# Last stage's weights loaded and taken apart during the third layer, and the third layer's rows kept on chip only

## What was changed

The third `layer` gets the last stage's weights. SyncE loads `Wd1` as one piece and `Wd2` as four, each 128 x 1024, through three buffers `raw`: three pieces and the column of biases `bd1` at group 1, the other two at group 8. VectorE takes one piece apart (a copy to `hi`, a subtraction for `lo`) at the end of its steps 3, 5, 7, 9 and 11. The results stay in SBUF for `network_outputs`, which no longer loads these weights, takes nothing apart and has no waits for that; it loads three rows of biases and then its first `x1b` at once, and only GpSimd waits for the three. The third layer no longer stores its rows to `h_dram`, and its SyncE and VectorE streams have no loop: all steps are written out. The junk output `unread4` becomes bfloat16 in all layers, and the third layer's own weights and the column `bd1` are placed at the far end of SBUF.

```diff
@@ -1670,12 +1670,12 @@
                                         ALU.is_equal).then_inc(sel_done.sem, 1)
 
 
-def layer_weights(nc, ctx, number):
+def layer_weights(nc, ctx, number, side):
 
     w = Env()
 
     def sb(name, shape):
-        return ctx.enter_context(nc.sbuf_tensor(f"weights{number}_{name}", shape, F32))
+        return ctx.enter_context(nc.sbuf_tensor(f"weights{number}_{name}", shape, F32, side=side))
 
 ...
@@ -1696,13 +1696,28 @@
         sp.dma_start(to[:], of.partition_broadcast(P)).then_inc(weights_in, 16)
 
 
-def layer(nc, env, number, weights, h_dram):
+def output_weights(nc, ctx, column):
+
+    w = Env()
+
+    def sb(name, shape, dt=F32):
+        return ctx.enter_context(nc.sbuf_tensor(f"outputs_{name}", shape, dt))
+
+    w.wd1 = [sb(f"wd1_{n}", [P, KH, MID], F32R) for n in ("hi", "lo")]
+    w.wd2 = [sb(f"wd2_{n}", [P, KM, D], F32R) for n in ("hi", "lo")]
+    w.bd1_col = column[:]
+    return w
+
+
+def layer(nc, env, number, weights, h_dram, outputs=None, output_rows=None):
 
 
...
         R = 4
+        RAW = 3
+        APART = (3, 5, 7, 9, 11)
         wa, wb_whole, ba_col, bb_b, ng_b, nb_b = weights.wa, weights.wb, weights.ba_col, weights.bb_b, weights.ng_b, weights.nb_b
         wb = [sb(f"wb_{n}", [P, KH, HID], F32R) for n in ("hi", "lo")]
         means = sb("means", [P, KH + 1])
@@ -1710,7 +1725,8 @@
         aT = [sb(f"aT_{n}", [P, 2, KH, GROUP], F32R) for n in ("hi", "lo")]
         h_row = sb("h_row4", [P, R, SUB, HID])
         z = sb("z", [P, R, SUB, HID])
-        unread = sb("unread4", [P, SUB, HID])
+        raw = sb("raw", [P, RAW, KH * MID]) if outputs else None
+        unread = sb("unread4", [P, SUB, HID], BF16)
         square = sb("square4", [P, 2, SUB])
         rstd = sb("rstd4", [P, 2, SUB])
         a_ps = [ps(f"a_ps{i}", [P, GROUP]) for i in range(2)]
@@ -1718,6 +1734,9 @@
         zT_ps = [ps(f"zT_ps{i}", [P, GROUP]) for i in range(4)]
 
         split = sem("split4")
+        raw_in = [sem(f"raw_in{i}") for i in range(RAW)]
+        column_in = sem("column_in")
+        raw_apart = sem("raw_apart")
         h_in = [sem(f"h4_in{u}") for u in range(R)]
         h_out = sem("h4_out")
         a_done = done("a_done")
@@ -1737,8 +1756,22 @@
         T = GROUPS
         SPLITS = 8
 
+        def piece(i):
+
+            if i == 0:
+                return [w[:].rearrange("p k n -> p (k n)") for w in outputs.wd1]
+            return [w[:, i - 1, :] for w in outputs.wd2]
+
         @block.sync
         def _(sp):
+            def fetch(i):
+                if i >= RAW:
+                    sp.wait_ge(raw_apart, 2 * (i - RAW) + 2)
+                if i == 0:
+                    sp.dma_start(raw[:, 0, :].rearrange("p (k n) -> p k n", n=MID), output_rows[0].rearrange("(k p) n -> p k n", p=P)).then_inc(raw_in[0], 16)
+                else:
+                    sp.dma_start(raw[:, i % RAW, :], output_rows[1][(i - 1) * P:i * P, :]).then_inc(raw_in[i % RAW], 16)
+
             def rows(g):
                 return h_dram[bass.ds(g * GROUP, GROUP), :].rearrange("(s p) d -> p s d", p=P)
 
@@ -1747,12 +1780,25 @@
                     if inside(g - R, T):
                         sp.wait_ge(h_done.sem, h_done.after(g - R))
                     sp.dma_start(h_row[:, u], rows(g)).then_inc(h_in[u], 16)
-                if inside(g - 3, T):
+                if outputs and g == 1:
+                    for i in range(RAW):
+                        fetch(i)
+                    with nc.allow_non_contiguous_dma("a column of weights"):
+                        sp.dma_start(outputs.bd1_col, output_rows[2].rearrange("(k p) -> p k", p=P)).then_inc(column_in, 16)
+                if outputs and g == 8:
+                    for i in range(RAW, 1 + KM):
+                        fetch(i)
+                if not outputs and inside(g - 3, T):
                     sp.wait_ge(h_done.sem, h_done.after(g - 3))
                     sp.dma_start(rows(g - 3), env.rows[:, bass.ds((g - 3) * SUB, SUB), :]).then_inc(h_out, 16)
 
-            run(sp, T, R, 3, step)
-            sp.wait_ge(h_out, GROUPS * 16)
+            if outputs:
+                for g in range(T + 3):
+                    step(g, g % R, g // R)
+                sp.wait_ge(column_in, 16)
+            else:
+                run(sp, T, R, 3, step)
+                sp.wait_ge(h_out, GROUPS * 16)
 
         @block.tensor
         def _(pe):
@@ -1884,6 +1930,13 @@
             v.tensor_tensor(wb[1][:], wb_whole[:], wb[0][:].bitcast(F32), ALU.subtract).then_inc(split, 1)
             for m in range(KH):
                 rest_a(0, 0, m)
+
+            def take_apart(i):
+                hi, lo = piece(i)
+                dve.wait_ge(raw_in[i % RAW], i // RAW * 16 + 16)
+                v.tensor_copy(hi, raw[:, i % RAW, :]).then_inc(raw_apart, 1)
+                dve.wait_ge(raw_apart, 2 * i + 1)
+                v.tensor_tensor(lo, raw[:, i % RAW, :], hi.bitcast(F32), ALU.subtract).then_inc(raw_apart, 1)
 
             def plus(g, u, s):
                 t = g * SUB + s
@@ -1916,11 +1969,17 @@
                     dve.wait_ge(h_in[w], (q if u >= 2 else q - 1) * 16 + 16)
                     v.scalar_tensor_tensor(env.rows[:, bass.ds(k * SUB, SUB), :], z[:, w], 0.0, h_row[:, w], ALU.max,
                                            ALU.add).then_inc(h_done.sem, 1)
-
-            run(dve, T, R, 2, step, last=R)
-
-
-def network_outputs(nc, env, Wd1, bd1, Wd2, bd2, out_g, out_b, x1b_dram, out):
+                if outputs and g in APART:
+                    take_apart(APART.index(g))
+
+            if outputs:
+                for g in range(T + 2):
+                    step(g, g % R, g // R)
+            else:
+                run(dve, T, R, 2, step, last=R)
+
+
+def network_outputs(nc, env, weights, bd2, out_g, out_b, x1b_dram, out):
 
 
     with ExitStack() as ctx:
@@ -1928,11 +1987,9 @@
         sb, ps, sem, done = stage.sb, stage.ps, stage.sem, stage.done
         RO = 4
         RB = 2
-        wd1 = [sb(f"wd1_{n}", [P, KH, MID], F32R) for n in ("hi", "lo")]
-        wd2 = [sb(f"wd2_{n}", [P, KM, D], F32R) for n in ("hi", "lo")]
+        wd1, wd2, bd1_col = weights.wd1, weights.wd2, weights.bd1_col
         hT = [sb(f"hT_{n}", [P, 2, 2, KH, PAIR], F32R) for n in ("hi", "lo")]
         dT = [sb(f"dT_{n}", [P, 2, KM, GROUP], F32R) for n in ("hi", "lo")]
-        bd1_col = sb("bd1_col", [P, KM])
         g_b = sb("g_b", [P, D])
         bb_b = sb("bb_b", [P, D])
         x1b = sb("x1b", [P, RB, D])
@@ -1948,7 +2005,6 @@
         hT_ps = ps("hT_ps5", [P, 2, KH, PAIR])
 
         weights_in = sem("weights_in5")
-        split = sem("split5")
         bias_done = sem("bias_done5")
         x1b_in = [sem(f"x1b_in{u}") for u in range(RO)]
         out_done = [sem(f"out_done{u}") for u in range(RO)]
@@ -1971,8 +2027,7 @@
         block = ctx.enter_context(nc.Block())
         T = TILES
         U = 2 * SUB
-        LOADS = 6 * 16
-        WHOLE = 4
+        LOADS = 3 * 16
 
         def products(out, lhs, rhs, n_k):
 
@@ -1993,14 +2048,8 @@
         @block.sync
         def _(sp):
 
-            sp.dma_start(x1b[:].rearrange("p s d -> p (s d)")[:, 0:KH * MID], Wd1.rearrange("(k p) n -> p k n", p=P)).then_inc(weights_in, 16)
-            sp.dma_start(x1o[:], Wd2.rearrange("(k p) n -> p k n", p=P)).then_inc(weights_in, 16)
-            with nc.allow_non_contiguous_dma("a column of weights"):
-                sp.dma_start(bd1_col[:], bd1.rearrange("(k p) -> p k", p=P)).then_inc(weights_in, 16)
-            for to, of in ((x1b[:, 1, :], bd2), (g_b[:], out_g), (bb_b[:], out_b)):
+            for to, of in ((x1o[:, RO - 1, :], bd2), (bb_b[:], out_b), (g_b[:], out_g)):
                 sp.dma_start(to, of.partition_broadcast(P)).then_inc(weights_in, 16)
-            sp.wait_ge(split, WHOLE)
-            sp.wait_ge(bias_done, 1)
 
             def step(t, u, q):
                 if inside(t, T):
@@ -2024,9 +2073,8 @@
         @block.gpsimd
         def _(pool):
             pool.wait_ge(weights_in, LOADS)
-            nc.gpsimd.tensor_tensor(bb_b[:], bb_b[:], x1b[:, 1, :], ALU.subtract).then_inc(bias_done, 1)
+            nc.gpsimd.tensor_tensor(bb_b[:], bb_b[:], x1o[:, RO - 1, :], ALU.subtract).then_inc(bias_done, 1)
             pool.wait_ge(bias_done, 1)
-            pool.wait_ge(split, WHOLE)
 
             def step(t, u, q):
                 r = u % RO
@@ -2068,7 +2116,6 @@
 
             turn(0)
             turn(1)
-            pe.wait_ge(split, WHOLE)
             for m in range(KM):
                 first(0, 0, m)
 
@@ -2116,7 +2163,6 @@
                 nc.scalar.activation(rstd[:, i, c:c + 1], square[:, i, c:c + 1], ACT.Sqrt, bias=env.eps[:, 1:2],
                                      scale=1.0 / D).then_inc(sqrt_done[i].sem, 1)
 
-            act.wait_ge(weights_in, LOADS)
             part_h(0, 0)
             part_h(1, 1)
             for m in range(KM):
@@ -2146,13 +2192,6 @@
             v = nc.vector
             w_done.open(dve)
```

(19 more changed lines are left out.)

## The program it belongs to

```python
h = layernorm(x, ln_in_g, ln_in_b)
h = relu(h @ W1 + b1) @ W2 + b2                     # 256 features
for i in range(3):
    z = h + segment_sum(h[src], dst, num_segments=n)
    z = relu(z @ layer_Wa[i] + layer_ba[i]) @ layer_Wb[i] + layer_bb[i]
    h = h + relu(layernorm(z, layer_ng[i], layer_nb[i]))
delta = relu(h @ Wd1 + bd1) @ Wd2 + bd2             # 256 -> 512 -> 1024
y = layernorm(x + delta, out_g, out_b)
out = _layernorm(x + y)
```

## Baseline

| what | us |
|---|---|
| median of three runs (lowest to highest) | 3482.88 (3482.82 to 3483.78) |
| the profiled execution's own time | 3479.24 |
| its span in the trace | 3477.5 |
| TensorE, busy in the span | 2898.7 (83%) |
| VectorE, busy in the span | 2129.3 (61%) |
| ScalarE, busy in the span | 1752.8 (50%) |
| GpSimd, busy in the span | 1463.5 (42%) |

### Its profile

One profiled execution on the slowest core, in us unless ns is written; L12 is line 12 of the kernel. 1 busy time (PEld: TensorE's weight loads), 2 busy tenths in 40 slices (PEclk: granted clock), 3 DMA queues, 4 the chain that ended last, 5 costly groups with the idle time before them and its releaser, 6 DMA issues. The chain is left out here.

```text
span 3477.5 us, 58471 instructions
## 1 busy us (share of the span) xinstructions
PE 2898.7 (83%) x17260; PEld 2421.3 (70%) x17260; DVE 2129.3 (61%) x3875; ACT 1752.8 (50%) x3559; POOL 1463.5 (42%) x1535
## 2 busy tenths in 40 slices
PE   0799992346677999999999879967977986999998
PEld 0799991224456999999999756645755665888886
DVE  7466666888654666656665325723752575777777
ACT  0565650013153444444444446745754664777777
POOL 1677507773281222222222373374357232333333
PEclk9999995568698999999999999999999997999999
DMA  0555534441663333333333233442443343444443
GB/s 6 163 154 157 154 122 136 126 128 50 219 183 117 121 120 118 121 121 118 119 116 113 87 105 100 140 116 86 134 135 103 104 140 125 148 151 151 149 149 139
DMA packets 246428, 438.67 MB, mean 126 GB/s; under 512 B 36748, under 2 KB 165558, under 8 KB 246278
## 3 DMA queue, kind: packets, MB, share of 16 engines
q1 hardware_dynamic: 154518, 284.34, 25.6%
q10 hardware_dynamic: 61840, 87.75, 6.9%
q0 software_dynamic: 29920, 64.64, 6.9%
HBM read 279.34 MB, written 157.06 MB: 125 GB/s over the span
## 5 line engine op out<-in xcount | busy, mean ns | idle before, releaser
L1297 POOL TENSOR_TENSOR mid_x_buf<-mid_x_buf,mid_bd_b 128x256 f32<-128x256 f32 x320 | 237.6, 778 | 665.8 <-ACT mid_xn L1414 665.8
L2036 POOL TENSOR_TENSOR post_x1o<-post_x1b,post_bb_b 128x1024 f32<-128x1024 f32 x80 | 192.3, 2404 | 379.3 <-DMA post_x1b<-x1b_rows 379.3
L1639 PE MATMUL sum_bank<-sum_h_src,sum_sel_l 128*128 x1056 | 266.1, 397 | 94.3 <-SPq L1608 61.7
L1619 POOL DMA_INDIRECT sum_h_src<-h_rows,packed x294 | 283.0, 963 | 89.5 <-issue 84.1
L1856 POOL TENSOR_TENSOR layer_z<-layer_z,weights_nb_b 128x256 f32<-128x256 f32 x240 | 171.8, 748 | 339.5 <-DVE layer_z L1900 339.5
L1639 PEld LDWEIGHTS sum_bank<-sum_h_src,sum_sel_l 128*128 128x128 f32 x1056 | 193.0, 193 | 168.7 <-issue 146.6
L1668 DVE TENSOR_TENSOR sum_sel_l<-iota_row,pointers 128x512 f32<-128x512 f32 x132 | 90.9, 692 | 287.6 <-PE sum_bank L1639 276.5
L1529 DVE TENSOR_TENSOR mid_hidT_lo<-mid_hid,mid_hidT_hi 128x256 fp32r<-128x256 f32 x160 | 93.7, 585 | 241.3 <-ACT mid_hidT_hi L1429 241.3
L1766 PE MATMUL layer_a_ps<-layer_zT,weights_wa 128*128 128x512 f32 x480 | 217.4, 596 | 1.3 <-DVE layer_aT_lo L1870 1.3
L577 DVE TENSOR_TENSOR pre_xT_lo<-pre_xT_ps,pre_xT_hi 128x1024 fp32r<-128x1024 f32 x80 | 98.0, 1225 | 163.5 <-ACT pre_xT_hi L512 163.5
L1255 PE MATMUL mid_w_ps<-mid_xnT_hi,inputs_w_hi 128*128 128x256 f32 x1280 | 181.8, 284 | 1.3 <-DVE mid_xnT_lo L1493 1.0
(11 more groups left out here) (279 smaller groups left out, 8000.9 us busy)
## 6 DMA issues: line engine op xcount, KB each, us to landing
x1b_rows<-mid_x_buf ACTq DMA_DIRECT2D x80, 512.0 KB, 3.4
post_x1b<-x1b_rows SPq DMA_DIRECT2D x80, 512.0 KB, 3.4
pre_x_buf<-in_x_dram SPq DMA_DIRECT2D x79, 512.0 KB, 3.8
mid_x_buf<-in_x_dram SPq DMA_DIRECT2D x79, 512.0 KB, 4.4
out_dram<-post_x1o SPq DMA_DIRECT2D x78, 512.0 KB, 2.6
layer_h_row<-h_rows SPq DMA_DIRECT2D x60, 512.0 KB, 4.4
h_rows<-rows SPq DMA_DIRECT2D x60, 512.0 KB
scores_prow<-pair_pointers SPq DMA_DIRECT2D x44, 256.0 KB, 3.3
```

What stands on the lines that cost most here:

```text
L1297: ins = nc.gpsimd.tensor_tensor(x_buf[:, s, n:n + HID], x_buf[:, s, n:n + HID], bd2_b[:, n:n + HID], ALU.add)
L1619: pool.indirect_dma_start(out=h_src[:, i, :], out_offset=None, in_=h_dram, in_offset=bass.IndirectOffsetOnAxis(ap=env.packed[:, i, 0:1], a ...
L1639: nc.tensor.matmul(bank[:, bass.ds(tile & (BANKS - 1), 1), 0:HID], sel[:, k // QUAD % R, u, :], h_src[:, bass.ds(item, 1), :], start=False ...
L2036: nc.gpsimd.tensor_tensor(x1o[:, r, :], x1b[:, u % RB, :], bb_b[:], ALU.add).then_inc(x1o_done.sem, 1)
```

## Expected

The prediction took waits, not TensorE, to bound the kernel where the change acts. Its terms, -21.3 - 3.0 + 3.6 = -20.7 us, gave 3462.2 us, range 3457 to 3470.

## On the chip

Run time went down by 0.67%.

| | before | changed |
|---|---|---|
| median of four runs, us | 3483.30 (3482.82 to 3483.78) | 3459.93 (3456.66 to 3463.10) |
| span of the profiled execution, us | 3477.5 | 3454.9 |
| GpSimd, VectorE, ScalarE, TensorE busy, us | 1463.5, 2129.3, 1752.8, 2898.7 | 1462.3, 2126.8, 1753.0, 2896.3 |

The changed kernel takes 0.9933 of the time before (95% interval 0.9916 to 0.9950), 23.4 us less. The busy times hardly differ: what went was waiting.

The account below looks back on a forecast made before the run.

Parts of the forecast that it names:

- Loads and taking apart leave TensorE's path: Last stage, between TensorE's first two transposes: 23.60 us of waiting shrink to about 2.3 us, so -21.3 us.
- The last store no longer holds the barrier: Third layer's last rows to last stage's first transpose: no store to wait for, 0.8 us allowed for barrier, -3.0 us.
- VectorE's work comes back in the layer: Third layer: each of five pieces takes VectorE 1.8 us against 1.08 idle, pushing about 0.7 us through, +3.6 us.
- The biases and first rows stay hidden: Last stage: three bias broadcasts and first rows, sent ahead of TensorE's first product, should stay hidden; no size given.
- The strongest way to slower: Third layer: subtractions at 3.25 us cost 14.3 us, written-out streams 13 us, giving 3486 us; chance of slower 0.03.
- The sum: Whole kernel: -21.3 - 3.0 + 3.6 = -20.7 us, predicting 3462.2 us.

## Review

### Why the prediction was right, and what it left out

The main cause of the gain is one interval at the start of the last stage: from TensorE's first group of transposes to its second 25.54 us passed before and 4.31 us after, because neither the loads of weights and biases nor the taking apart of the weights stands between them any more. That is -21.23 us, and it went to the end undiminished: from the first product of `delta` to the end of the span both traces need the same time, 565.66 and 565.61 us.

- **Loads and taking apart leave TensorE's path (said: -21.3).** Right, -21.23. The chain between the two transposes is now ScalarE's copy (1.02) and VectorE's subtraction (1.22), and TensorE's idle time there fell from 23.60 us to 2.37. With the loads moved and the weights still taken apart in the last stage, the interval was 9.99 us: the waits for loads were worth 15.55 us (2.03 of them because one subtraction, 3.25 us before, then took 1.22), moving the taking apart 5.68. The 15.55 us are not the moved loads alone, for in that run ScalarE and VectorE also no longer waited for the rows of biases, and no run separates the two. An estimate from its trace: the biases were in 7.55 us after the first transpose, and VectorE began 0.18 us after it, so about 7.4 us are the wait that was dropped, and about 6 us the loads that were moved.
- **The last store no longer holds the barrier (said: -3.0, with 0.8 for the barrier).** Right: from the end of the last rows to the first transpose 3.89 us passed before and 0.84 after. With the stores alone put back into the changed kernel it was 3.97 us, while the layer's steps kept their length; so the stores cost the wait for the last one, and no cost of their traffic shows in the layer.
- **VectorE's work comes back in the layer (said: +3.6, five times what exceeds the idle 1.08 us).** Right in size and in mechanism: the layer between its first and last rows grew from 131.03 us to 134.72, by 3.69, of which 3.49 us lie in the 15 steps among which the five pieces stand. With each copy and each subtraction put into a step of its own it was 131.10 us, though VectorE did the same work. A piece costs what sticks out of the gap in one step. It follows that moving the taking apart gained little in the changed kernel: 5.68 us saved at the start of the last stage, 3.66 paid in the layer (134.72 against 131.06 with the loads alone moved).
- **The biases and first rows stay hidden (said without a price).** Right: GpSimd had two tiles of first rows with the biases added ready at 2888.08 us, and VectorE first read one at 2899.61.
- **The strongest way to slower (subtractions of 3.25 us, and 0.65 us lost per written-out step).** Neither came. In the layer a subtraction of 1,024 columns took 1.22 or 1.23 us, and steps without a piece took 7.42 to 7.47 us with the loop and, but for one of 7.33, 7.43 to 7.45 without it.
- **The sum (said: -20.7 us, 3462.2 us).** The three terms add up to 3.69 - 3.05 - 21.23 = -20.59 us in the traces. The measured median, 3459.93 us, is 2.3 us lower than forecast. The step that missed is the one not spoken of: that everything ahead of the change would take the same time. In the traces it did not, by -1.83 us: -1.56 of it is the start of the third layer, where TensorE's granted clock fell to its lower level in the trace before and not in the trace after (16 transposes took 3.56 and 1.97 us). With the loads alone moved the 16 transposes took 3.62 us again, and with the stores alone put back 3.67, both behind the same code, so this is no effect of the change that these runs show.

How far the medians carry is seen from the third layer's first transposes: in the five traces (the kernel before, the changed kernel and three variants of it) they began between 2706.20 us and 2713.48 us, though no variant differs from the changed kernel in anything ahead of them but the names and places of later buffers. What made that difference stays open. Differences of 2 or 3 us between these kernels are therefore read from stretches of the traces, and the medians bear out only the whole gain.

### What to carry to other kernels

A stage that begins by loading and preparing its weights puts loads, preparation and first products one behind the other; here, with the loads moved into a stage that had time for them and each engine waiting only for what it reads, 15.55 of 21.23 us went though the preparation stayed. Both parts count: look for engines that wait for loads which they do not read. Work moved onto an engine with idle time is free only if it fits one gap of the loop in which TensorE waits for that engine: cut it into parts that fit, and look at how long the step gets. A store whose data nobody reads costs its landing if a barrier stands behind it.

### What the runs showed of the hardware

VectorE and GpSimd held each other up. In the kernel before the 1,024-column subtraction took 3.25 us (2888.30 to 2891.55), while GpSimd was at work in the same stretch on the biases:

```profile
2887.61 2.85 POOL L2027 TENSOR_TENSOR post_bb_b<-post_bb_b,post_x1b 128x1024 f32<-128x1024 f32 x1 [18.92 <-DMA post_bb_b<-in_L_gnn_out_b_dram]
```

GpSimd's operation ended at 2890.46, and from there to the end of the subtraction 1.09 us pass. With the loads alone moved, GpSimd was idle during that subtraction, and it took 1.22 us. There the roles were exchanged at a later subtraction: the one of 4,096 columns (2874.15 to 2878.57) was under way when GpSimd began at 2877.33, kept its 4.42 us (4.43 in the kernel before, beside an idle GpSimd), and GpSimd's operation took 3.45 us where it takes 2.38 in the changed kernel. The one that came second waited; the two did not share. The Trainium skill, page "SBUF — State Buffer", section "Who interferes with whom", states this rule: a VectorE instruction with two inputs in SBUF and a GpSimd instruction that reads SBUF contend for a shared pair of ports, and the second to issue blocks fully. These traces agree, in both orders: the instruction that came second ended within 0.2 us of the other's end plus its own time alone (1.22 us for VectorE's, 2.38 for GpSimd's).

A pause of 3.2 to 4.4 us at the same place in the code did not always have the same clock behind it: the first 16 transposes of the third layer took 1.97, 2.89, 3.56, 3.62 and 3.67 us in the five traces. The mean granted clock over the 4 us from 2707 us was 1.00 where they took 1.97 us (the changed kernel) and 0.57 where they took 3.56 (the kernel before).
